# Two row buffers for x tiles, and another order of the next expert's weight chunks

**Trace summary.** How to read it: one execution, slowest core, us unless ns; L and a number is a source line. 1 busy time by engine, 2 the same in 40 slices (tenths; PEclk the granted TensorE clock), 3 DMA queues, 4 the chain that set the end, 5 groups by cost and what they waited for, 6 DMA issues and landing times.

```text
span 2793.4 us, 38987 instructions; the slowest of 8 cores (2754.3 to 2793.4 us)
## 1 busy us (share of the span) xinstructions
PE 2641.8 (95%) x14028; PEld 1243.9 (45%) x14028; DVE 660.1 (24%) x1083; ACT 433.5 (16%) x488; POOL 574.4 (21%) x572
## 2 busy tenths in 40 slices
PE   6979999999899999999988999998999998999999
PEld 2434445444444444444443444443444443444444
DVE  0244410113011211111111111111111111445455
ACT  0244421210000011111111111111111111000000
POOL 1000010002200000000343444443444430111111
PEclk9989999999899999999999999999999999999999
DMA  9997888789399986664578868578785449987776
GB/s 155 182 209 201 214 152 163 118 144 107 35 213 234 145 152 145 138 141 113 164 150 189 205 147 196 121 185 208 140 200 120 138 101 293 234 261 220 241 217 212
DMA packets 291438, 482.03 MB, mean 173 GB/s; under 512 B 182640, under 2 KB 207424, under 8 KB 271552
## 3 DMA queue, kind: packets, MB, share of 16 engines
q0 software_dynamic: 158800, 243.21, 47.3%
q1 hardware_dynamic: 91472, 119.93, 16.6%
q10 hardware_dynamic: 40992, 116.41, 12.5%
HBM read 1755.18 MB, written 158.38 MB: 685 GB/s over the span
## 4 chain that ended last, share of the span: by engine, by line
PE 74%; DMA 20%; issue 2%; POOL 1%; ACT 1%; DVE 1%; SPq 1%; DVEq 0%; ACTq 0%; POOLq 0%
PE psA L501 21%; PE psB L430 12%; PE psA L430 12%; DMA gc<-w_gate,gidx 10%; PE psB L535 9%; PE psB L574 7%; PE psA L559 6%; DMA gc<-w_up,gidx 3%; DMA wk<-w_qkv 1%; PE psA L364 1%; PE psB L460 1%; DMA wT<-W_d 1%; DMA xT<-xnb 1%; PE psB L364 1%; DMA dn<-wd_d,didx 1%
## 5 line engine op out<-in xcount | busy, mean ns | idle before, releaser
L501 PE MATMUL psA<-gc,tokT 128*128 (+1 forms) x3520 | 808.4, 388 | 72.2 <-DMA gc<-w_gate,gidx 61.4
L501 PEld LDWEIGHTS psA<-gc,tokT 128*128 128x128 bf16 x3520 | 347.5, 99 | 501.3 <-issue 122.9
L535 PE MATMUL psB<-dn,hT 128*128 128x512 bf16 x1760 | 391.5, 381 | 5.7 <-DMA dn<-wd_d,didx 5.6
L838 DVE TENSOR_TENSOR hb<-sil,psA 128x512 bf16<-128x512 bf16 x110 | 70.7, 684 | 894.8 <-PE psA L501 847.7
L535 PEld LDWEIGHTS psB<-dn,hT 128*128 128x128 bf16 x1760 | 172.6, 98 | 215.9 <-issue 10.4
L574 PE MATMUL psB<-vv,PT 128*128 128x512 bf16 x1024 | 226.5, 382 | 9.6 <-DMA PT<-Pb 9.6
L1013 ACT ACTIVATE sil<-psA 128x512 bf16<-128x512 f32 x110 | 59.7, 595 | 1081.8 <-PE psA L501 988.0
L559 PE MATMUL psA<-xT,tokT 128*128 128x512 bf16 x1024 | 223.8, 379 | 0.0
L846 DVE COPY yb<-psB 128x512 f32<-128x512 f32 x220 | 152.2, 692 | 206.7 <-PE psB L535 199.7
L1147 POOL DMA_INDIRECT gc<-w_gate,gidx x150 | 148.8, 992 | 219.1 <-PE psA L501 183.9
L1147 POOL DMA_INDIRECT gc<-w_up,gidx x150 | 148.7, 992 | 178.6 <-PE psA L501 149.7
(11 more groups left out here) (177 smaller groups left out, 1871.9 us busy)
## 6 DMA issues: line engine op xcount, KB each, us to landing
y_d<-yb ACTq DMA_DIRECT2D x78, 512.0 KB
wd_d<-w_down POOLq DMA_DIRECT2D x32, 1024.0 KB, 33.9
xch<-x SPq DMA_DIRECT2D x16, 1024.0 KB, 7.1
ysh_d<-yb ACTq DMA_DIRECT2D x32, 512.0 KB
pre<-x SPq DMA_DIRECT2D x16, 1024.0 KB, 4.9
ysh<-ysh_d SPq DMA_DIRECT2D x16, 1024.0 KB, 10.3
out<-pre ACTq DMA_DIRECT2D x64, 256.0 KB, 10.9
lu<-w_qkv POOLq DMA_DIRECT2D x6, 2048.0 KB, 32.3
```

What stands on the lines that cost most here:

```text
L501: last = te.matmul(bank(psA, 2 * part + n), tokT[i % 3][:, k * 128:(k + 1) * 128], w, start=(k == 0), stop=(k == 15))
L535: last = te.matmul(bank(psB, c), hT[i % 2][:, k * 128:(k + 1) * 128], dn[:, o:o + 512], start=(k == 0), stop=(k == 7))
L838: ve.tensor_mul(hb[i % 2][:, n * 512:(n + 1) * 512], sil[:, n * 512:(n + 1) * 512], bank(psA, 2 + n)).then_inc(s_h, 1)
```

**Old kernel.**

- time, median of 3 runs: 2789.51 us (2776.36 to 2915.29)
- profiled execution: its time / its span: 2795.48 us / 2793.4 us
- spans of the 8 cores: 2754.3 to 2793.4 us
- TensorE (PE) busy: 2641.8 us, 95%
- VectorE / ScalarE / GpSimd busy: 24% / 16% / 21%
- mean granted TensorE clock, core 0: 0.970
- gate and up matmuls (L501): busy / idle just before them: 808.4 us / 72.2 us
- down matmuls (L535): busy / idle just before them: 391.5 us / 5.7 us
- DMA moved / mean: 482.03 MB / 173 GB/s

**Reference program.**

```python
xn = layernorm(x)
qkv = xn @ w_qkv.T + b_qkv; q, k, v = split(qkv, 3)
attn = softmax(q @ k.T / sqrt(2048)) @ v @ w_out.T + b_out
h = rmsnorm(xn) * rms_weight
p = softmax(h @ router_w)              # 8 experts
topv, topi = top_k(p, 2); topv /= sum(topv)
moe = sum over the two chosen e: topv * (silu(h @ w_gate[e]) * (h @ w_up[e])) @ w_down[e]
shared = silu(h @ sw_gate) * (h @ sw_up) @ sw_down
out = x + attn + moe + shared          # w_gate, w_up: 2048 x 1024; w_down: 1024 x 2048
```

**Modification.** A second row buffer `xnb2`, at 48 KB, takes the odd x tiles below 12; ScalarE waits for the transpose of two tiles ago instead of the last one, up to tile 11. The next expert's chunks 0, 2, 3, 1 are read in tiles 0, 1, 2, 3 of the present expert instead of 0, 1, 2, 3. An expert with fewer tiles has the rest in its last tile.

```diff
--- before.py
+++ after.py
@@ -24,6 +24,7 @@
 NS = 39
 TS = 16
 TL = TS + NS - 1
+PLACE = (0, 3, 1, 2)
 EPS_LN = 1e-5
 EPS_RMS = 1e-6
 SCALE = 1.0 / math.sqrt(float(D))
@@ -40,6 +41,10 @@
 
 def place(b):
     return FIRST8[b] if b < 8 else (b // 4, b % 4)
+
+
+def xn_home(t, one, two):
+    return two if t < 12 and t % 2 == 1 else one
 
 
 def st_need(b):
@@ -200,6 +205,7 @@
         htb = at("htb", 180, [128, D], BF16)
         wrow = at("wrow", 192, [128, D], F32)
         xnb = at("xnb", 200, [128, D], BF16)
+        xnb2 = at("xnb2", 48, [128, D], BF16)
         dn = at("dn", 128, [128, 8 * D], BF16)
         tokT = [at(f"tokT{i}", 164 + 4 * i, [128, D], BF16) for i in range(3)]
         rows = [at(f"rows{i}", 176 + 4 * i, [128, D], BF16) for i in range(2)]
@@ -738,7 +744,7 @@
                                             op0=ALU.mult, op1=ALU.add)
                 ve.drain()
                 for c in range(4):
-                    ve.tensor_scalar(mc[:, :], ntt[:, :], float(c), None, op0=ALU.min)
+                    ve.tensor_scalar(mc[:, :], ntt[:, :], float(PLACE[c]), None, op0=ALU.min)
                     ve.drain()
                     ve.tensor_tensor(mc[:, :], mc[:, :], it[:, :], op=ALU.is_equal)
                     ve.drain()
@@ -939,9 +945,11 @@
 
             def ln_apply(t):
                 sc.wait_ge(s_coef, t + 1)
-                if t >= 1:
+                if t >= 12:
                     sc.wait_ge(s_X, 16 * t)
-                sc.activation(xnb[:, :], xch[t % 2][:, :], AF.Identity, bias=nms[t % 2][:, :],
+                elif t >= 2:
+                    sc.wait_ge(s_X, 16 * (t - 1))
+                sc.activation(xn_home(t, xnb, xnb2)[:, :], xch[t % 2][:, :], AF.Identity, bias=nms[t % 2][:, :],
                               scale=sr[t % 2][:, 0:1]).then_inc(s_xn, 1)
                 sc.wait_ge(s_t1, t + 1)
                 if t >= 1:
@@ -1228,8 +1236,10 @@
 
             def ln_out(t):
                 sp.wait_ge(s_xn, t + 1)
+                if t == 12:
+                    sp.wait_ge(s_X, 16 * 12)
                 sp.dma_start_transpose(v3(xT[t // 4], 16)[:, :, (t % 4) * 128:(t % 4 + 1) * 128],
-                                       xnb[:, :]).then_inc(s_X, 16)
+                                       xn_home(t, xnb, xnb2)[:, :]).then_inc(s_X, 16)
                 sp.wait_ge(s_ht, t + 1)
                 sp.dma_start(out=d_htp[t * 128:(t + 1) * 128, :], in_=htb[:, :]).then_inc(s_ho, 16)
 
```

**Estimate beforehand.** TensorE was taken to set the end in both touched stretches, apart from short waits; 2789.5 us less 16 for the row buffer and 28 for the chunk order gave 2746 us, range 2718 to 2784.

**After the run.** Faster: a run takes 1.0% less time than it did.

| | before | full change |
|---|---|---|
| time, median | 2783.36 us (4 runs) | 2745.11 us (4 runs, 2740.93 to 2754.98) |
| ratio, 95% interval | | 0.9896 [0.9858, 0.9934] |
| profiled execution: its time / its span | 2795.48 / 2793.4 us | 2740.93 / 2739.4 us |
| spans of the 8 cores | 2754.3 to 2793.4 us | 2710.5 to 2739.4 us |

The full change is 1.04% faster, about 29 us by the ratio; the two medians lie 38 us apart. Runs in which one die was slowed are left out of every ratio, but not out of the medians.

The account below looks back on a forecast made before the run.

Parts of the forecast that it names:

- Two reads collided: Expert tiles: a chunk alone needs 16.8 us of some 18.6 us; chunks overlapping another read need 20.8 to 25.2 us.
- the closest pair: Expert tiles, chunk issues after the change: the two issued nearest each other would be 14 us apart.
- The room of a chunk: Expert tiles: time from a chunk's issue until wanted, three quarters of gate and up plus one down, some 18.6 us.
- The term for the order: Expert tiles: the new chunk order removes 40% of 72 us of TensorE stands before weight chunks, 28 us.
- The forecast's case for the other side: DMA total load sets the pace; chunk 1 late at every next expert's gate, 7 times 4 us against 16 gained: 2802 us.
- the one on the row buffer: First 240 us: second buffer removes some 13 us of TensorE's long small-copy wait plus about 3 us of slow matmuls, 16 us.
- the case that had the best chance: Whole kernel: measured time within 2% of before, chance 0.67.

**Why the prediction was right in its time and wrong in one of its two terms.**

**The main cause** of the measured 1.04% (29 us) is the new order of the chunks. By itself it gave 0.62% and, in another timing, 0.93%; the second row buffer by itself gave nothing that could be measured (ratio 0.9995, interval 0.9954 to 1.0036). The stage of the expert tiles, from the first chunk issue to the last gate or up matmul, took 942.2 and 937.8 us (mean of the cores) in the two traces with the old order of the four chunks, and 912.2 to 919.2 us, 916.0 on average, in the five with the new one: 24 us less.

**Two reads collided, and both collisions were found.** The forecast said that a chunk of weights just fits into its time alone and is late when it overlaps another read, that before the change chunk 3 left 10 us ahead of chunk 0 after an expert of four tiles, and that chunk 1 fell on the down weights. The runs bear this out. Chunk 0 was 6.4 us late after experts of four tiles and 0.8 us after those of five; with only the last two chunks swapped, so that the last one was issued 14 us ahead of it, the wait was 2.9 us, and with the change's order, 19 us ahead, 0.1 us. With the old order and the down weights not read at all, the wait in an expert's third tile went from 29.6 to 2.0 us a core. The forecast called 14 us the closest pair after the change; that is chunk 3 ahead of chunk 1, and that is where the new wait arose. Two of its smaller figures need a word. The room of a chunk, 18.6 us, is right, but the three quarters of gate and up and the one down from which the forecast made it are 17.3 us; the rest is the 1.3 us of transposes between gate and up. And chunk 2 is issued 4.8 us later behind the down weights than chunk 1 was (1923.38 against 1918.58 us on GpSimd, core 0, before), not 3.5, as the same transposes lie between.

In both pairs it is the later read that is late: chunk 3 stood 1.4 us late where chunk 0 stood 6.4. This agrees with the Trainium skill, DMA: Bandwidth & Descriptors, section Two DMAs through the same engine are not ordered, that within one queue of a DMA engine descriptors start in order. All chunks and the down weights are issued by GpSimd to one queue.

**The term for the order was of about the right size.** It was put at 28 us, 40% of the 72 us that core 0 stood before these matmuls; the 40% is an estimate with no sum behind it. The timings give 17 and 26 us for the order alone. The waits fell from 66.3 to 43.2 us a core, 35%. Between the same two traces the stage fell by 30.0 us: the other 7 us are matmuls that ran faster, as TensorE's busy time in the stage went from 875.0 to 868.1 us a core and its mean granted clock from 0.967 to 0.983. After one stand of 7.43 us the granted clock was 0.73 for 10 us, and 32 matmuls took 9.79 us against 7.07.

**What was gained was partly given back.** The forecast's case for the other side was that chunk 1, now read in the last of four tiles, would be late at the next expert's gate every time, some 4 us. It was late 48 of 56 times, by 3.2 us when it happened, 24 times at the next expert's gate and 24 times at the fifth tile of an expert that has one. The waits in first and fifth tiles rose from 7.2 to 18.9 us a core, and those in fourth tiles from 6.1 to 9.2. But the second tile won 21.5 us and the third 16.4, so that 23 us remained. That case had the price nearly right and lacked the winnings it is set against.

**The step that failed** is the one on the row buffer: that with a second buffer "ScalarE writes its tile at once and VectorE goes on", and that ScalarE has a block to spare before the store of the other copy, worth 16 us. ScalarE did write at once. But the x tiles are loaded, the rows transposed and the copies stored from one queue, SyncE's, in this order, and the issue of a transpose held that queue for up to 18.0 us on core 2. SyncE's timeline after, core 2 (start us, us, line, operation):

```profile
130.54 12.37 SPq L1241 DMA_TRANSPOSE xT<-xnb  x1
144.00 0.34 SPq L1244 DMA_DIRECT2D htp_d<-htb  x1
...
161.08 18.00 SPq L1241 DMA_TRANSPOSE xT<-xnb  x1
179.18 5.21 SPq L1244 DMA_DIRECT2D htp_d<-htb  x1
184.55 0.61 SPq L1250 DMA_DIRECT2D xch<-x  x1
185.25 9.42 SPq L1241 DMA_TRANSPOSE xT<-xnb  x1
```

and what ScalarE and VectorE, in their own timelines of the same core, wait for meanwhile:

```profile
125.07 2.09 ACT L952 ACTIVATE xnb<-xch,nms,sr 128x2048 bf16<-128x2048 f32 x1 [0.56 <-ACT ev L924]
140.19 3.73 ACT L957 ACTIVATE htb<-xch,sr 128x2048 bf16<-128x2048 f32 x1 [13.03 <-DMA htp_d<-htb]
...
193.16 3.78 ACT L957 ACTIVATE htb<-xch,sr 128x2048 bf16<-128x2048 f32 x1 [18.34 <-DMA htp_d<-htb]
```

```profile
142.60 2.47 DVE L616 BATCH_NORM_STATS2 st<-xch 128x6 f32<-128x512 f32 x4 [12.38 <-DMA xch<-x]
...
195.06 2.47 DVE L616 BATCH_NORM_STATS2 st<-xch 128x6 f32<-128x512 f32 x4 [17.18 <-DMA xch<-x]
```

Before, on core 0, ScalarE stood at the same point of the work for the transpose:

```profile
142.88 2.10 ACT L944 ACTIVATE xnb<-xch,nms,sr 128x2048 bf16<-128x2048 f32 x1 [16.17 <-DMA xT<-xnb]
```

On every core the 26 to 35 us that ScalarE waited for transposes became 23 to 36 us for the `htb` store, and VectorE's wait for x rose from 1 to 13 us to 25 to 38 us. VectorE reaches the small copy hardly sooner: TensorE's wait for it went from 16.4 to 13.6 us (mean of the cores), where the forecast leaves some 4; with one buffer and the new order it was 13.3 us in one trace, so that even the 3 us are not clearly the buffer's. The DMA engines were busy 92 to 104% of the time from 100 to 230 us, core by core, in both traces. The Trainium skill, DMA: Bandwidth & Descriptors, section Issuing engines are not separate DMA queues, states that transfers issued from any engine run on the same 16 DMA engines; the trace agrees as far as SyncE's issues were held just while those engines had no time left, with the loads of q and k weights going. That a free DMA, or another queue for the x loads, would take the waits away was not tried.

**Why 2746 us came out all the same:** the forecast's 44 us is 1.58% of its starting time, 2789.5 us; the measured ratio is 1.04%, about 29 us. The start itself was some 6 us above the median of before with one more run (2783.36), and the two medians lie 38 us apart where the ratio gives 29. With these 15 us the sum hit the time (2745.11) though one term of 16 us is not there; that it came within 1 us is luck. The range of 2718 to 2784 us and the case that had the best chance, within 2% (0.67), came true as well.

**What to carry to other kernels.**

Where a transfer just fits into its time, count how far apart issues stand against how long one transfer takes, wherever something else shares the queue: an order with the same bytes in the same tiles can be worth a per cent. Before buying a buffer to take away a wait, follow the queue that feeds the buffer: if the queue itself is held, the wait moves to the next thing in it. Where the slowest of several cores sets the time and their work is shaped by data, read the longest core beside the mean: with the chunks read in the order 0, 2, 1, 3 the expert stage had a lower mean than with the change's 0, 2, 3, 1 (909.5 against 915.0 us, each without the second buffer), but about the same longest core (925.2 and 927.4 us), and the kernel was no faster (0.9940 and 0.9938 of before). And ask of a stand whether the work that stands uses what it stands for: before, 61.4 of the 66.3 us a core were stands for chunks that only a later tile multiplies by.

**What the runs showed of the hardware that had not been expected.**

The issue of a DMA transpose occupied SyncE's queue for very different times. On core 2, after, eight of them between 100 and 230 us, with the DMA engines full (1.03), took 2.0 to 18.0 us each, three of them 11.9 us or more; the seven between 250 and 340 us took 1.8 to 4.5 us. An indirect DMA whose indices are all out of bounds still costs GpSimd 0.99 us, the same as one that reads a chunk. Behind stands of 5.74 to 10.26 us 32 matmuls ran 25 to 40% longer (8.88 to 9.79 us against 7.07), at a granted clock of 0.73 to 0.81 in the 10 us from their start where it was 1.00 before, so that waits cost more than their own length: 23.1 us less of them shortened the stage by 30.0 us.
